# GpSimd makes the low halves of each weight unit in four instructions, and TensorE waits for them piece by piece

### What does this kernel compute?

```python
def big_layer(x, ctx, Wq, Wk, Wv, Wo, bo, col_bias):      # layers 0, 1, 3
    q, k, v = heads(x @ Wq), heads(ctx @ Wk), heads(ctx @ Wv)   # 16 heads of 64
    logits = q @ k.T * 64 ** -0.5 + col_bias                # 112 x 375 for each head
    return merge(softmax(logits) @ v) @ Wo + bo + x

def small_layer(x, ctx, wq, wk, wv, wo, norm_w):            # layer 2
    q, k, v = heads(rmsnorm(x, norm_w) @ wq), heads(ctx @ wk), heads(ctx @ wv)
    return merge(softmax(q @ k.T * 16 ** -0.5) @ v) @ wo + x
```

### What was edited?

The subtraction of a weight unit becomes four GpSimd instructions of 128 x 256, one for each chunk (320 columns wide in the one unit that also holds the values of layer 2; the first unit of values, of which GpSimd makes two chunks, has two). Each adds one to the semaphore. TensorE's first product of a unit waits for each chunk ahead of the chunk's first pass. The counts that the DMA queue waits for follow. The rest is as before.

```diff
@@ -275,6 +275,10 @@
 
             return slice(e * HD, (e + 1) * HD)
 
+        def value_splits(u):
+
+            return CTC // 2 + CTC * u
+
         def values_width(u):
             return VW if u == V2_UNIT else QW
 
@@ -293,10 +297,10 @@
                 if u == 2:
                     sp.wait_ge(sems["pe_p"], NUMBER[("keys", 0, 1)] + 1)
                 elif u > 2:
-                    sp.wait_ge(sems["pool_wk"], u - 2)
+                    sp.wait_ge(sems["pool_wk"], CTC * (u - 2))
                 sp.dma_start(wk_raw[:, u % 2], io["wk"][u]).then_inc(sems[f"dma_wk{u % 2}"], 16)
                 if u >= 2:
-                    sp.wait_ge(sems["pool_wv"], u - 1)
+                    sp.wait_ge(sems["pool_wv"], value_splits(u - 2))
                 if u == 2:
                     sp.wait_ge(sems["dve_wv"], 1)
                 if u == V2_UNIT:
@@ -345,11 +349,13 @@
 
         @block.tensor
         def _(pe):
-            def three(dst, lhs, rhs, count):
+            def three(dst, lhs, rhs, count, arrives=None, before=0):
 
                 total = len(PASSES) * count
                 for i in range(total):
                     c, (a, b) = i // len(PASSES), PASSES[i % len(PASSES)]
+                    if arrives and i % len(PASSES) == 0:
+                        pe.wait_ge(sems[arrives], before + c + 1)
                     last = nc.tensor.matmul(dst, lhs(a, c), rhs(b, c), start=(i == 0), stop=(i == total - 1))
                 return last
 
@@ -364,20 +370,17 @@
                                                 start=(c == 0), stop=(c == CTC - 1))
                     return last
 
-                if p == 0:
-                    pe.wait_ge(sems["pool_wk"], u)
                 return three(dst[:, 0:TP], lambda a, c: wk[a][:, u % 2, c, p * P:(p + 1) * P],
-                             lambda a, c: ctxT[a][:, c, :], CTC)
+                             lambda a, c: ctxT[a][:, c, :], CTC, "pool_wk" if p == 0 else None, CTC * (u - 1))
 
             def values(dst, u, t):
-                if t == 0:
-                    pe.wait_ge(sems["pool_wv"], u + 1)
-                    if u == 0:
-                        pe.wait_ge(sems["dve_ctx"], CTC)
-                        pe.wait_ge(sems["dve_wv"], 1)
+                if t == 0 and u == 0:
+                    pe.wait_ge(sems["pool_wv"], CTC // 2)
+                    pe.wait_ge(sems["dve_ctx"], CTC)
+                    pe.wait_ge(sems["dve_wv"], 1)
                 width = values_width(u)
                 return three(dst[0:TK, 0:width], lambda a, c: ctxT[a][:, c, t * TK:(t + 1) * TK],
-                             lambda a, c: wv[a][u % 2][:, c, 0:width], CTC)
+                             lambda a, c: wv[a][u % 2][:, c, 0:width], CTC, "pool_wv" if t == 0 and u else None, value_splits(u - 1))
 
             def warm_up(count):
 
@@ -842,14 +845,14 @@
             def keys_weights(u):
 
                 pool.wait_ge(sems["act_wk"], u)
-                low(wk[LO][:, u % 2], wk_raw[:, u % 2], wk[HI][:, u % 2]).then_inc(sems["pool_wk"], 1)
+                for c in range(CTC):
+                    low(wk[LO][:, u % 2, c], wk_raw[:, u % 2, c], wk[HI][:, u % 2, c]).then_inc(sems["pool_wk"], 1)
 
             def values_weights(u):
                 pool.wait_ge(sems["act_wv"], u + 1)
-
-                chunks = slice(0, CTC // 2 if u == 0 else CTC)
                 width = slice(0, values_width(u))
-                low(wv[LO][u % 2][:, chunks, width], wv_raw[u % 2][:, chunks, width], wv[HI][u % 2][:, chunks, width]).then_inc(sems["pool_wv"], 1)
+                for c in range(CTC // 2 if u == 0 else CTC):
+                    low(wv[LO][u % 2][:, c, width], wv_raw[u % 2][:, c, width], wv[HI][u % 2][:, c, width]).then_inc(sems["pool_wv"], 1)
 
             def scale_probs(n):
```

### Where does the old version spend its time?

How to read it: one execution, slowest core, us unless ns; L and a number is a source line. 1 busy time by engine, 2 the same in 40 slices (tenths; PEclk the granted TensorE clock), 3 DMA queues, 4 the chain that set the end, 5 groups by cost and what they waited for, 6 DMA issues and landing times.

```text
span 234.5 us, 4368 instructions; the slowest of 8 cores (230.3 to 234.5 us)
## 1 busy us (share of the span) xinstructions
PE 220.5 (94%) x1542; PEld 196.0 (84%) x1542; DVE 162.5 (69%) x460; ACT 128.2 (55%) x336; POOL 72.6 (31%) x50
## 2 busy tenths in 40 slices
PE   6499999969999999999989999999999799999994
PEld 5359899859988999999878799879988699988892
DVE  1446578976578843766987974578899438868972
ACT  2244378545566442668546664558778425554750
POOL 1033425712544340127935513013862500000000
PEclk9999899979999999999999999999999999999999
DMA  5999799942022586002640403000000000000000
GB/s 107 265 305 306 253 251 325 328 152 89 13 79 89 103 230 207 4 0 49 185 128 14 138 30 91 1 1 3 0 0 4 0 0 4 0 0 3 0 3 20
DMA packets 8292, 22.17 MB, mean 95 GB/s; under 512 B 880, under 2 KB 3808, under 8 KB 7888
## 3 DMA queue, kind: packets, MB, share of 16 engines
q1 hardware_dynamic: 8272, 21.90, 31.7%
HBM read 21.78 MB, written 0.11 MB: 93 GB/s over the span
## 4 chain that ended last, share of the span: by engine, by line
PE 80%; DVE 9%; DMA 3%; issue 3%; ACT 2%; SPq 1%; POOL 1%; DVEq 0%; ACTq 0%
PE bank L353 48%; PE bank L475 9%; PE bank L460 7%; PE bank L517 5%; PE bank L399 4%; PE bank L363 3%; DMA wk_raw<-in_wk 3%; DVE pT_lo L660 2%; PE bank L492 2%; DVE chosen L674 1%; PE bank L453 1%; DVE probs L719 1%; DVE chosen L672 1%; PE bank L424 1%; ACT pT_hi L539 1%
## 5 line engine op out<-in xcount | busy, mean ns | idle before, releaser
L353 PE MATMUL bank<-wv_hi,ctxT_hi 128*125 128x256 f32 (+1 forms) x144 | 44.1, 307 | 1.2 <-DVE v_lo L660 0.8
L353 PE MATMUL bank<-wv_lo,ctxT_hi 128*125 128x256 f32 (+1 forms) x144 | 41.2, 286 | 0.0
L353 PE MATMUL bank<-wv_hi,ctxT_lo 128*125 128x256 f32 (+1 forms) x144 | 41.1, 286 | 0.0
L836 POOL TENSOR_TENSOR wv_lo<-wv_raw,wv_hi 128x1024 fp32r<-128x1024 f32 (+2 forms) x12 | 28.7, 2394 | 36.2 <-ACT wv_hi L539 36.2
L582 ACT ACTIVATE probs<-probs,neg_max 112x375 f32<-112x375 f32 x64 | 38.2, 605 | 3.1 <-DVE neg_max L719 3.1
L836 POOL TENSOR_TENSOR wk_lo<-wk_raw,wk_hi 128x1024 fp32r<-128x1024 f32 (+1 forms) x12 | 27.8, 2318 | 30.1 <-ACT wk_hi L539 30.1
L539 ACT ACTIVATE pT_hi<-bank 125x336 fp32r<-125x336 f32 x64 | 25.3, 446 | 16.2 <-PE bank L475 16.2
L353 PE MATMUL bank<-ctxT_hi,wk_hi 128*128 128x376 f32 x92 | 32.7, 356 | 0.0
L660 DVE TENSOR_TENSOR pT_lo<-bank,pT_hi 125x336 fp32r<-125x336 f32 x64 | 29.5, 501 | 3.5 <-ACT pT_hi L539 3.2
L353 PE MATMUL bank<-ctxT_lo,wk_hi 128*128 128x376 f32 x92 | 30.9, 335 | 0.0
L353 PE MATMUL bank<-ctxT_hi,wk_lo 128*128 128x376 f32 x92 | 30.7, 334 | 0.0
(11 more groups left out here) (95 smaller groups left out, 451.1 us busy)
## 6 DMA issues: line engine op xcount, KB each, us to landing
wv_raw<-in_wv SPq DMA_DIRECT2D x11, 512.0 KB, 4.8
wk_raw<-in_wk SPq DMA_DIRECT2D x11, 512.0 KB, 5.9
wo<-in_wo SPq DMA_DIRECT2D x3, 1024.0 KB, 13.6
x_wq<-in_wq SPq DMA_DIRECT2D x2, 1024.0 KB, 9.4
wk_raw<-in_wk SPq DMA_DIRECT2D x3, 256.0 KB, 7.7
x_wq<-in_wq SPq DMA_DIRECT2D x1, 768.0 KB, 10.0
ctx_raw<-in_ctxT SPq DMA_DIRECT2D x2, 376.0 KB, 6.0
wv_raw<-in_wv_wide SPq DMA_DIRECT2D x1, 640.0 KB, 4.3
```

Of the source, the lines that this page charges most:

```text
L353: last = nc.tensor.matmul(dst, lhs(a, c), rhs(b, c), start=(i == 0), stop=(i == total - 1))
L836: return nc.gpsimd.tensor_tensor(dst, raw, hi.bitcast(F32), ALU.subtract)
```

### How long did it take before?

| | |
|---|---|
| time, median of 3 | 236.46 us (lowest 236.39) |
| the profiled execution | 236.59 us, its span 234.5 us on the slowest core, 230.3 to 234.5 us over the 8 cores |
| TensorE busy | 220.5 us (94%) |
| VectorE busy | 162.5 us (69%) |
| ScalarE busy | 128.2 us (55%) |
| GpSimd busy | 72.6 us (31%), 50 instructions |
| chain that ended last | TensorE 80%, VectorE 9%, DMA 3%, GpSimd 1% |

### What was predicted before the run?

TensorE (94% busy) was taken to bound the kernel. Gains of 1.2 (pT_lo wait), 1.2 (clock) and 0.5 (v_lo wait), 2.9 us, less 0.3 for GpSimd, net about 2.6 off 236.46: 233.8 us, range 231.0 to 237.0.

### What happened to the run time?

Change in run time: -2.4%.

The kernel after takes 230.81 us (median; 230.10 to 231.09), before 236.43 us: a ratio of 0.9759 (95% interval 0.973 to 0.9788), 5.6 us less. The profiled execution took 230.1 us; its span is 228.2 us on the slowest core, 226.6 to 228.2 us over the eight.

What follows compares the result with a forecast made beforehand.

Steps and rivals of the forecast that it cites:

- That the finer waits of TensorE gain nothing: At TensorE's waits for weight low halves: GpSimd is always done before, so finer waits by themselves gain nothing.
- That a VectorE step on SBUF tiles is held until the GpSimd instruction ends, and gets in between two: VectorE beside GpSimd subtractions: with pieces of about 0.74 us a step waits under 0.8 us, not up to 2.4.
- the way by which the change could have cost time: VectorE fails to get in between pieces; GpSimd-scaled heads come 0.6 to 1.2 us later; time about 239 us.
- The wait for pT_lo, 1.2 of 1.8 us to go: TensorE's longest wait on VectorE, after the step at 45.09 us: about 1.2 of its 1.8 us goes.
- The clock after the wait, 1.2 of 1.7 us back: Right after the pT_lo wait, clock 0.65 for 4.9 us costs 1.7 us; about 1.2 us of it goes.
- The wait for v_lo at 119 us, 0.5 of 0.8 us: TensorE's 0.8 us wait for v_lo, which follows two blocked VectorE steps: about 0.5 us goes.
- GpSimd's price, 0.57 us a unit, 0.3 us of it on the path: GpSimd pays 0.57 us a unit, some 12 us over 22 units; 0.3 us shows where probabilities queue behind two units.

### Why was the prediction right about the cause and too small in the size?

The main cause of the 5.6 us: VectorE no longer stands behind GpSimd instructions of 2.4 us. With four pieces in one unit of the keys and one of the values alone, the two that stood in VectorE's way at 40 to 47 us, the kernel took 232.33 us of 236.42; with these two whole again and all others cut, 233.87 us. With GpSimd's work left as it was and only one VectorE step taken out of the way of one GpSimd instruction, it took 232.63 us. In that stretch TensorE had waited 1.8 us for pT_lo, the low half of a head's transposed probabilities, which VectorE writes, and had run at a lower clock right after it. That is some 3.6 of the 5.6 us; the rest comes from two later waits of the same kind (1.6 us) and one held step at 22 us (0.7 us), less 0.4 us that GpSimd's longer work costs.

- *That the finer waits of TensorE gain nothing:* right. With the four pieces and a single wait for the last of them the kernel took 230.65 us, as fast as after the change.
- *That a VectorE step on SBUF tiles is held until the GpSimd instruction ends, and gets in between two:* right. The longest normalisation of a head's probabilities fell from 2.62 us to 1.02 us, of which 0.42 us is its own work. Line 729 before is line 732 after (min/median/max in ns, first and last start), first before, then after:

```profile
L729 DVE TENSOR_SCALAR probs<-probs,row_inv x48: 414/417/2616, 30.1 to 225.9; 112x375 f32<-112x375 f32 x48
```

```profile
L732 DVE TENSOR_SCALAR probs<-probs,row_inv x48: 414/417/1020, 29.0 to 219.8; 112x375 f32<-112x375 f32 x48
```

  The mean of these steps fell far less, from 561 to 536 ns: VectorE is still held, and oftener (13 of the 48 took over 0.5 us, before 8), but by one piece at a time: beside pieces no step of VectorE was held over 0.61 us on core 6. So the way by which the change could have cost time, VectorE not getting in between the pieces, was not seen. What gains is that each single delay is shorter. The Trainium skill, page "SBUF — State Buffer", section "Who interferes with whom", has a rule of this kind for VectorE steps in a two-port mode: whichever of the two engines issues first "gets the shared pair for the whole instruction", and the other blocks. The traces agree in the times: the step of 0.42 us took up to 2.62 us behind an instruction of 2.4 us, and 1.02 us behind pieces of 0.7; that it runs in such a mode no run here shows.
- *The wait for pT_lo, 1.2 of 1.8 us to go:* this term was too small; 2.0 us went (the list of waits counts 1.83 us of idle time, but TensorE's products start 0.17 us apart and take 0.33 us each, and their starts moved by 2.0). The prediction followed the one held step at 45.09 us and left TensorE the rest of a piece. Before it, at 40.83 us, another step had been held 2.2 us by the unit of the keys; both delays shrink, so VectorE begins pT_lo 3.7 us earlier (at 44.39 in place of 48.07 us) while TensorE was only 1.1 us earlier on its way there, and no wait is left. With the step at 45.09 us moved away and the earlier one held as before, the wait was gone too, but with 0.1 us to spare. The two steps before the change:

```profile
40.82 2.40 POOL L836 TENSOR_TENSOR wk_lo<-wk_raw,wk_hi 128x1024 fp32r<-128x1024 f32 x1
40.83 2.61 DVE L729 TENSOR_SCALAR probs<-probs,row_inv 112x375 f32<-112x375 f32 x1
...
45.09 2.01 DVE L672 TENSOR_SCALAR chosen<-col,tok 112x375 f32<-112x375 f32 x1
```

- *The clock after the wait, 1.2 of 1.7 us back:* 1.6 us came back, since with no wait left the clock did not fall there. Before, seven of the eight cores ran 3.4 us at half of the full clock (1.2 in place of 2.4 GHz) around 47 to 54 us. On the eighth, core 2, TensorE had the same wait of 1.83 us but kept the full clock, and there the change gained 2.0 us at the wait and 0.1 us behind it, which parts the two terms. With the two units whole again, six of eight cores ran at half clock after the wait, and on the other two the same wait of 1.83 us left the clock full; in the four kernels without the wait (after the change, with a single wait for four pieces, with only the two units cut, with the VectorE step moved) no core did so in that stretch.
- *The wait for v_lo at 119 us, 0.5 of 0.8 us:* the largest miss. The sum left out a wait of 0.4 us for kT_lo at 115 us (kT_lo and v_lo are the low halves of keys and values, written by VectorE too), and the two gave 1.6 us, by the n-th matmul of one trace beside the n-th of the other on core 6. Here too two held steps stood close together. The first ended in the wait for kT_lo; the second, held over an end of one GpSimd instruction and all of the next, in the wait for v_lo. The stretch before the change:

```profile
111.81 2.62 DVE L729 TENSOR_SCALAR probs<-probs,row_inv 112x375 f32<-112x375 f32 x1
111.83 2.39 POOL L836 TENSOR_TENSOR wv_lo<-wv_raw,wv_hi 128x1024 fp32r<-128x1024 f32 x1
...
115.01 0.38 PE L353 MATMUL bank<-wv_hi,ctxT_hi 128*125 128x256 f32 x1 [0.41 <-DVE kT_lo L660]
...
115.29 3.23 DVE L674 SCALAR_TENSOR_TENSOR chosen<-col,tok,chosen 112x375 f32<-112x375 f32 x1
...
115.75 2.38 POOL L836 TENSOR_TENSOR wk_lo<-wk_raw,wk_hi 128x1024 fp32r<-128x1024 f32 x1
```

  After, the two steps took 0.79 and 0.82 us, and both waits are gone. With only the units at 40 to 47 us cut, both waits stayed in the list, 0.4 and 0.8 us, and the stretch gave nothing; with those two whole and all others cut, it gave the same 1.6 us. No run cut only the units that stand beside these two steps.
- *Left out of the sum:* the bias step at 22.29 us, held 1.3 us. TensorE's products there came 0.7 us earlier on cores 0 to 3, which had the full clock, and 0.8 us on cores 4 to 7, which before had a granted clock of 0.81 from 21 us on, for 4.8 to 6.2 us. With that unit left whole (only the two units at 40 to 47 us cut, or only the VectorE step moved) the step was held as before, cores 0 to 3 gained nothing there and cores 4 to 7 0.1 to 0.2 us, with the full clock on all eight. So 0.7 us is the held step's, and the held step alone doesn't lower the clock; what did stays open.
- *GpSimd's price, 0.57 us a unit, 0.3 us of it on the path:* near. Four pieces took 2.82 us from first to last, 0.43 us more than one instruction of 2.39; its busy time rose from 72.6 to 83.7 us, and 0.4 us came back late, at 169 to 176 us, in each kernel in which the units there were cut and in no other, at the transposes of probabilities that GpSimd scales; TensorE's waits for the probabilities that GpSimd scales went from 0.7 to 0.8 us.

So the mechanism held, and the step that failed is the size of the gain's terms. Forecast: 1.2 for the wait, 1.2 for the clock, 0.5 for the later wait and nothing for the step at 22 us, less 0.3: 2.6 us. Measured by stretches: 2.0, 1.6, 1.6 and 0.7, less 0.4: 5.5 us, where the kernel's time fell by 5.6, to just below the range's low end of 231.0 us. Each wait was taken as if it could only shrink in part, though all delays ahead of it shrank; and two places where VectorE was held, ahead of kT_lo and at 22 us, were not in the sum.

### What carries over to other kernels?

Look for VectorE steps that take several times their usual time, and see whether a long GpSimd instruction runs beside them and ends with them; cutting that instruction cost GpSimd little here (2.39 to 2.82 us for four pieces) and held each delay to less than one piece (0.61 us at most on core 6). Count all delays that lie ahead of a wait, not the last one, and add the clock that TensorE loses behind the wait. Moving the one VectorE step that meets the long instruction can give much of the gain without touching GpSimd: here 3.8 of the 5.6 us.

### What did the runs show of the hardware?

- Under one GpSimd subtraction (38.46 to 40.88 us before) VectorE's maximum of scores and its pT_lo, which take one input from PSUM, ran in their usual 0.54 and 0.46 us each, while the normalisation at 40.83 us, from SBUF to SBUF, was held for 2.2 us by the next. The Trainium skill, page "SBUF — State Buffer", section "Who interferes with whom", says that a VectorE instruction with at most one SBUF input, outside its two-port modes, does not contend with GpSimd; the traces agree.
- A held step does not always get in at the next end of a GpSimd instruction. At 67.90 us it did. At 115.29 us it had waited 0.5 us when GpSimd's instruction ended at 115.79, and stood through all of the next, 3.23 us in total; it took 3.23 us again in both other kernels in which the units there were whole. What decides this was not tried.
- GpSimd is held in turn: four pieces took 2.81 us where VectorE did not meet them and up to 3.25 us where it did. The piece right behind a VectorE step that got in took 0.84 to 1.04 us, most others 0.73 to 0.75.
